# A state-space, attention and feed-forward kernel: side work reordered between stages, and stages begun earlier

**Profiler page.** How to read it: one execution, slowest core, us unless ns; L and a number is a source line. 1 busy time by engine, 2 the same in 40 slices (tenths; PEclk the granted TensorE clock), 3 DMA queues, 4 the chain that set the end, 5 groups by cost and what they waited for, 6 DMA issues and landing times. The chain is left out here.

```text
span 478.6 us, 4884 instructions
## 1 busy us (share of the span) xinstructions
PE 381.1 (80%) x1392; PEld 217.0 (45%) x1392; DVE 370.0 (77%) x626; ACT 261.1 (55%) x460; POOL 261.9 (55%) x273
## 2 busy tenths in 40 slices
PE   1969966969997674846998878987779788799784
PEld 1324422524442223633455435643357666387663
DVE  5899779976598946455999999999928984255466
ACT  2366797743758454625665545444527783433573
POOL 5828847855388793041888767777744605000340
PEclk9979978998998689789999989999979995999989
DMA  6244423340014250000122160000000000000001
GB/s 184 62 118 152 135 91 133 132 131 1 0 49 147 74 176 8 0 0 0 49 84 88 45 170 7 2 0 0 0 1 1 23 0 22 1 2 1 0 1 44
DMA packets 18026, 25.53 MB, mean 53 GB/s; under 512 B 2192, under 2 KB 7120, under 8 KB 18000
## 3 DMA queue, kind: packets, MB, share of 16 engines
q1 hardware_dynamic: 18000, 25.23, 17.3%
HBM read 23.92 MB, written 1.31 MB: 53 GB/s over the span
## 5 line engine op out<-in xcount | busy, mean ns | idle before, releaser
L498 POOL TENSOR_TENSOR prod<-hs,c_all 128x512 f32<-128x512 f32 x128 | 163.3, 1297 | 75.5 <-DVE hs L975 48.0
L1303 PE MATMUL ps<-prod,ident 128*128 128x512 f32 x256 | 133.1, 643 | 8.7 <-DVE y L994 4.6
L679 ACT ACTIVATE ps<-delta,a_sb 128x512 f32<-128x512 f32 x128 | 87.9, 691 | 68.1 <-DVE hs L975 67.3
L958 DVE TENSOR_TENSOR dbu<-ps,du 128x512 f32<-128x512 f32 x112 | 72.0, 677 | 15.9 <-PE ps L1297 15.7
L975 DVE TENSOR_TENSOR_SCAN hs<-ps,state,dbu 128x512 f32<-128x512 f32 x64 | 78.2, 1264 | 6.1 <-issue 6.1
L975 DVE TENSOR_TENSOR_SCAN hs<-ps,dbu 128x512 f32<-128x512 f32 x64 | 74.5, 1204 | 7.6 <-issue 5.4
L1303 PEld LDWEIGHTS ps<-prod,ident 128*128 128x128 f32 x256 | 50.8, 202 | 58.9 <-issue 38.4
L449 POOL TENSOR_TENSOR rstd<-var_eps,minus_half 128x4 f32<-128x4 f32 (+1 forms) x15 | 16.3, 1089 | 101.0 <-DVE var_eps L847 96.6
L1297 PE MATMUL ps<-b,bsel 96*128 96x512 bf16 x64 | 25.7, 402 | 37.1 <-DVE dbu L958 36.0
L1364 PEld LDWEIGHTS ps<-w_sb,u 128*128 128x128 f32 x256 | 35.7, 208 | 19.2 <-DVE u L1025 13.2
L1356 PE MATMUL ps<-xnT,w_sb 128*128 128x512 f32 x64 | 38.9, 704 | 7.0 <-DVE y L994 2.4
(11 more groups left out here) (126 smaller groups left out, 526.2 us busy)
## 6 DMA issues: line engine op xcount, KB each, us to landing
c_all<-bc_scratch SPq DMA_DIRECT2D x32, 512.0 KB, 3.7
b_rows<-bc_scratch SPq DMA_DIRECT2D x4, 1024.0 KB, 8.6
out_dram<-x_tok SPq DMA_DIRECT2D x4, 256.0 KB, 2.3
x_tok<-ttn_a_hidden_states_dram SPq DMA_DIRECT2D x2, 256.0 KB, 2.8
hs<-in_L_attn_a_conv_w_dram SPq DMA_DIRECT2D x1, 512.0 KB, 4.4
x_tok<-ttn_a_hidden_states_dram SPq DMA_DIRECT2D x1, 512.0 KB, 4.0
w_sb<-in_L_ffn_W_dram SPq DMA_DIRECT2D x2, 256.0 KB, 3.7
win_sb<-in_L_attn_a_W_in_dram SPq DMA_DIRECT2D x1, 256.0 KB, 3.5
```

Of the source, the lines that this page charges most:

```text
L498: g.tensor_tensor(prod[:, sl, :], hs[:, sl, :], c_row, ALU.mult).then_inc(prod_ready, 1)
L679: s.activation(ps[:, DA + h, :], delta[:, b, h, c * CH:(c + 1) * CH], ACT.Exp, scale=a_sb[:, h, bass.ds(i * NPT + r, 1)]).then_inc(dA_read ...
L958: v_.tensor_tensor(dbu[:, (2 * r + h) % SLOTS, :], ps[:, BB, :], du[:, b, h, c * CH:(c + 1) * CH], ALU.mult)\
L1303: mm(ps[:, YY + h, :], ident[:, :], prod[:, (2 * r + h) % SLOTS, :], start=is0(i) and r == 0, stop=True, skip_group_check=True).then_inc(y ...
```

**Starting point.**

| | before |
|---|---|
| median of 3 runs | 480.39 us |
| profiled execution, its own time | 480.41 us |
| span of its trace | 478.6 us |
| PE busy | 381.1 us (80%) |
| DVE busy | 370.0 us (77%) |
| ACT busy | 261.1 us (55%) |
| POOL busy | 261.9 us (55%) |
| mean granted clock | 0.923 |

**Computes.**

```
x = x + mamba(layernorm(x))     # rmsnorm, W_in, causal depthwise conv, silu, selective scan, gate, W_out
x = x + ffn(layernorm(x))
x = x + attn(layernorm(x))
x = x + ffn(layernorm(x))

# mamba, per batch; 256 channels e, 16 states n
u      = silu(dwconv(x_in));  z from the other half of W_in
delta  = softplus(dt_lr @ W_dt + b_dt);  A = -exp(A_log)
h_t    = exp(delta_t * A) * h_(t-1) + (delta_t * u_t) * B_t       # the scan, over 1024 positions
y_t    = sum_n h_t[n] * C_t[n] + u_t * D;   out = (y * silu(z)) @ W_out

# attention, per batch: softmax over axis 1 (the query axis)
scores = q @ k.T / sqrt(128);  attn = softmax(scores, axis=1);  out_j = sum_i attn[i, j] * v_i

# ffn, 512 hidden
hidden = x @ W1 + b1
q      = hidden + phase_const * (w_imag * sin(theta + 0.1 * hidden)) * 0.1
out    = relu(q) @ W2 + b2
```

**Patch.** It has five parts.

1. Batch 0's scan: `x1` of batch 1 (eight tiles) and the second normalisation `xn` (eight tiles) go from ScalarE to VectorE, beside the two silu visits; batch 1's turns and convolution come some steps earlier, its `z` projections later, and two steps are left without side work. `du` of batch 1 is computed by GpSimd behind the scan's last product.
2. Scan to feed-forward, both times: the first `up` is issued ahead of the last scan step, in another bank; the table load comes behind the first `turns` and `whole_turns`, and the silu of `zs` of batch 1 at n = 4. The final `y_sum` is as before.
3. Feed-forward of batch 0: the output of the scan is added straight from PSUM, and the normalisation of the second half is done by VectorE at n = 3 (before, GpSimd). The `up` of units 4 and 5 of a block comes behind `half_turn`, and sine and relu of two units are placed earlier.
4. Feed-forward to batch 1's scan: the scan's first steps are issued ahead of the turns and of the projections to q, k and v, which come beside steps 0 to 3. Attention's eight key tiles are spread over the steps by `KEY`; the copy of each key tile to `kstat` is gone.
5. Batch 1's scan to the next feed-forward: `half_turn(4)` and the last `p_v` come ahead of the last scan step.

The diff, cut; most removed lines of the three loops over batch 1's scan are left out.

```diff
 DA, BB, YY, SIDE = 0, 2, 3, 5
-UP, SUM = (1, 2, 4), (0, 3)
...
-    [("x", 1, 1, 1), ("norm", 1, 4), ("root", 4), ("x1", 0, 6)],
-    [("x_out", 1, 1), ("z", 1, 0), ("z", 1, 1), ("xn", 1, 0)],
-    outs("z", 1) + [("silu", 1)],
-    [("xdb", 1), ("xn", 1, 2)],
-    [("xdb_out", 1), ("b3_high", 1), ("dt", 1, 0), ("dt", 1, 1), ("xn", 1, 4)],
-    [("softplus", 1), ("norm", 1, 5), ("b3_rest", 1)],
-    [("du", 1), ("b3_mid", 1), ("xn", 1, 6)],
-    [("b3_low", 1), ("turn", 2), ("turn", 3)],
-    [("turned", 2), ("turned", 3), ("x", 2, 0, 0)],
-    [("x", 2, 0, 1), ("x1", 1, 0)],
+    [("x", 1, 1, 1), ("x1", 0, 6)],
+    [("x_out", 1, 1), ("z", 1, 0), ("z", 1, 1)],
+    outs("z", 1) + [("silu", 1), ("norm", 1, 4), ("root", 4)],
+    [("xdb", 1), ("turn", 2)],
+    [("xdb_out", 1), ("b3_high", 1), ("turned", 2), ("dt", 1, 0), ("dt", 1, 1)],
+    [("softplus", 1), ("norm", 1, 5), ("b3_rest", 1), ("turn", 3)],
+    [("du", 1), ("b3_mid", 1), ("turned", 3), ("x", 2, 0, 0)],
+    [("b3_low", 1), ("x", 2, 0, 1)],
     [("x_out", 2, 0), ("x", 2, 1, 0)],
-    [("x", 2, 1, 1), ("x1", 1, 2)],
+    [("x", 2, 1, 1)],
     [("x_out", 2, 1), ("x", 3, 0, 0)],
-    [("x", 3, 0, 1), ("x1", 1, 4)],
+    [("x", 3, 0, 1)],
     [("x_out", 3, 0), ("x", 3, 1, 0)],
-    [("x", 3, 1, 1), ("x1", 1, 6)],
-    [("x_out", 3, 1), ("silu", 2), ("z", 2, 0), ("z", 2, 1)],
-    outs("z", 2) + [("z", 3, 0), ("z", 3, 1)],
-    outs("z", 3) + [("xdb", 2)],
+    [],
+    [("x", 3, 1, 1)],
+    [("x_out", 3, 1), ("silu", 2), ("x1", 1)],
+    [],
+    [("xdb", 2)],
     [("xdb_out", 2), ("xdb", 3)],
     [("xdb_out", 3), ("b3_high", 2), ("dt", 2, 0), ("dt", 2, 1)],
     [("dt", 3, 0), ("b3_rest", 2)],
     [("dt", 3, 1), ("softplus", 2), ("b3_mid", 2)],
     [("b3_high", 3), ("b3_low", 2)],
-    [("b3_rest", 3)],
-    [("du", 2)],
-    [("b3_mid", 3), ("half_turn", 0)],
-    [("b3_low", 3), ("half_turned", 0), ("du", 3)],
+    [("b3_rest", 3), ("z", 2, 0), ("z", 2, 1)],
+    outs("z", 2) + [("z", 3, 0)],
+    [("b3_mid", 3), ("z", 3, 1), ("half_turn", 0)],
+    outs("z", 3) + [("half_turned", 0), ("b3_low", 3)],
...
+KEY = (3, 7, 10, 14, 17, 21, 24, 27)
+PROJECT = 21
+def key_tile_at(m, after):
+    return KEY.index(m - after) if m - after in KEY else None
 NORM_PARTS = 3
...
+            def delta_u(k):
+                b = k // NCH
+                pool.wait_ge(side_copied, DONE["dt1", k])
+                g.tensor_tensor(du[:, b, :, cols(k)], delta[:, b, :, cols(k)], u[:, b, :, cols(k)], ALU.mult).then_inc(du_ready, 1)
             def beside(n):
...
+            delta_u(NCH)
             add_b2(1)
+            delta_u(NCH + 1)
             normalise(2)
             normalise(3)
...
+            for m in range(2 * NST):
+                products(NCH + m // NST, m % NST // NPT, m % NPT)
+                if m == 26:
+                    normalise(4)
+            normalise(5)
             for g_, following in ((2, ()), (3, (6,)), (4, (7,)), (5, (8, 9, 10)), (6, (11,)), (7, ())):
                 add_b2(g_)
                 for i in following:
...
                     s.activation(sn[:, U % SLOTS, :], part[:, U % SLOTS, :], ACT.Sin, scale=-2 * PI_LO).then_inc(sin_ready, 1)
                 for n in range(len(units) + 3):
+                    if n in late:
+                        sine(units[n - 1])
                     aside(n)
                     if n < len(units):
                         turns(units[n])
-                    if n >= 1 and n - 1 < len(units):
+                    if n >= 1 and n - 1 < len(units) and n not in late:
                         sine(units[n - 1])
                     if n < len(units):
                         whole_turns(units[n])
+                    if n == 0 and groups[0] < 6:
+                        silu_sin_tables()
             def qkv_copies(b, h):
                 copy_out(("qkv", (b, h)), [qT(b)[:, cols(h)], kT(b)[:, cols(h)], flat(vt[:, h * HT:(h + 1) * HT, :])])
...
             def aside(n):
-                if n == 3:
-                    mamba_out(1)
-                elif n == 4:
+                if n == 4:
+                    s.activation(zs[:, 1, :, :], zs[:, 1, :, :], ACT.Silu).then_inc(z_ready, 1)
                     half_turned(1)
-            silu_sin_tables()
             ffn((0, 1), aside)
             exp_tables()
-            half_turned(2)
-            qkv_copies(0, 0)
...
+            for m in range(2 * NST):
+                q, n = NCH + m // NST, m % NST
+                if n == 0:
+                    act.wait_ge(du_ready, q + 1)
+                decays(q, n // NPT, n % NPT)
+                if m == NST:
+                    last_states(q - 1)
+                if m == 0:
+                    half_turned(2)
+                elif m == 1:
+                    qkv_copies(0, 0)
+                elif m == 2:
+                    half_turned(3)
+                elif m == 3:
+                    qkv_copies(0, 1)
+                J = key_tile_at(m, 2)
+                if J is not None:
+                    probabilities(J, 0, SIDE, 1 if J else 0)
+                J = key_tile_at(m, 3)
+                if J is not None:
+                    pT_copy(J, 0, SIDE, SIDE + 1, 1 if J else 0)
+                if m == PROJECT + 1:
+                    mamba_out(NCH)
             half_turned(4)
             def aside(n):
-                if n == 2:
+                if n == 4:
                     half_turned(5)
-                elif n == 4:
+                elif n == 5:
                     mamba_out(2 * NCH - 1)
                 elif n == 7:
                     half_turned(6)
...
                 for k in parts:
-                    if k == 1 and i:
-                        dve.wait_ge(xn_ready, 2 * BATCH + i)
+                    earlier = [j for j in range(i) if HALVES[j][2] == h]
+                    if k == 1 and earlier:
+                        dve.wait_ge(xn_ready, 2 * BATCH + earlier[-1] + 1)
                     moments_part(k, b, lo, hi)
             def norm_step(b, p):
...
+                    normalise(b, xn, rstd2, 0, TILES, xn_ready, HT)
             def step(name, k, *args):
...
                     half_norm(k, args)
+                elif name == "x1" and k:
+                    dve.wait_ge(x1_scales, k + 1)
+                    for t in range(TILES):
+                        ins = v_.tensor_scalar(x_of(k)[:, t, :], x_of(k)[:, t, :], one_rstd[:, t:t + 1], minus_mean_rstd[:, t:t + 1],
+                                               ALU.mult, ALU.add)
+                    ins.then_inc(x1_ready, 1)
                 elif name == "b3_high" and k == 0:
                     dve.wait_ge(side_copied, DONE["xdb", k])
                     v_.tensor_copy(b3[:, b, cols(k)], b3_full(k)).then_inc(b3_high, 1)
...
             def add_mamba(q):
                 b, c = q // NCH, q % NCH
-                dve.wait_ge(side_copied, DONE["out", q])
                 dve.wait_ge(x1_ready, b + 1)
                 xs = flat(x_of(b)[:, TPC * c:TPC * (c + 1), :])
-                chain.link(v_.tensor_tensor(xs, y2[:, 0, :], xs, ALU.add))
+                if q == 1:
+                    dve.wait_ge(side_filled, DONE["out", q])
+                    src = ps[:, BANK[FIRST["out", q]], :]
+                else:
+                    dve.wait_ge(side_copied, DONE["out", q])
+                    src = y2[:, 0, :]
+                v_.tensor_tensor(xs, src, xs, ALU.add).then_inc(mamba_added, 1)
+                dve.wait_ge(mamba_added, q + 1)
+            def half_normalise(i):
+                _, b, h = HALVES[i]
+                root_known(ROOTS_FIRST + i)
+                dve.wait_ge(side_filled, turned_out(i))
+                normalise(b, xn, rstd, h * HT, (h + 1) * HT, xn_ready, HT)
             def ffn(groups, aside):
...
                 n_units = len(units)
+                late = (2, 4) if groups[0] < 6 else ()
                 for n in range(n_units + 4):
                     aside(n, 0)
                     if n >= 1 and n - 1 < n_units:
                         quantum(units[n - 1])
+                    if n in late:
+                        relu(units[n - 1])
                     aside(n, 1)
                     if n < n_units:
                         minus_part(units[n])
                     aside(n, 2)
-                    if n >= 1 and n - 1 < n_units:
+                    if n >= 1 and n - 1 < n_units and n not in late:
                         relu(units[n - 1])
                     aside(n, 3)
                     if n >= 4 and units[n - 4] % FC == FC - 1:
...
+                    if q and n == 9:
+                        add_mamba(q - 1)
                     beside(NST * q + n)
                     if q and n == 1:
                         gate(q - 1)
-                    if q and n == 8:
-                        add_mamba(q - 1)
                 if q < NCH - 1:
                     first_drive(q + 1)
             def aside(n, j):
-                if j:
-                    return
-                if n == 1:
```

(205 more changed lines are left out.)

29 lines of the change are left out of this document (6 added, 23 removed).

**Outcome.** Run time went down by 1.6%.

Median 472.11 us (four runs, 471.23 to 473.61) against 480.05 us before: ratio 0.984, interval 0.982 to 0.987. That is 7.9 us, where 25 us were forecast, and outside the range of 445 to 467 us. The profiled executions have spans of 471.8 us and 478.6 us, so the traces show 6.8 us of the gain; the profiled execution of the changed kernel was the slowest of its four (473.61 us).

A forecast was written before the change was run, and what follows sets the result against it. VectorE was taken to bound the kernel in both scans, idling at stage borders on chains through other engines. Gains of 5 + 3 + 8 + 5 + 4 = 25 us gave 455.4 us, range 445 to 467 us.

The forecast's parts named there:

- the split: Feed-forward of four groups: its split ups (units 4 and 5 coming later) were to cost 1 us.
- that scan's start: Feed-forward to batch 1's scan: only moments and first dbu need stand between; first scan near 212.5 us, 10 us gained.
- The border in front of the four groups: Batch 1's scan to next feed-forward: of waits of 4.01 and 3.97 us about 6 go, less 1 for split ups.
- Batch 0's scan: Filling VectorE's idle time with x1 and xn and relieving ScalarE gains perhaps 4 us net.
- Batch 0's border and feed-forward: Early first up, table load and silu moved behind: 5 us; shorter chain inside: 4 us less 1 for later ups.
- Batch 1's scan: 2 us given back, as turns and q, k, v load TensorE beside the first steps; VectorE bounds the rest.
- The rival of the forecast: TensorE limits both scans, early start lost to stalls, added VectorE work falls outside gaps: 484 us; slower given 0.04.

**Why the forecast had the direction right and the size wrong.**

**Main cause of the measured time.** The gain comes from starting batch 1's scan 12.5 us earlier (222.13 to 209.62 us), 8.6 us of it at the border where turns and q, k, v had stood ahead; with these put back ahead of the scan the kernel took 479.8 us, so the move alone is worth 7.7 us. The main loss is the split order of the second feed-forward block (the ups of its units 4 and 5 held back until the second half is turned): with only that undone the kernel took 465.4 us, 6.7 us less, 5.3 us of it in this stage. The forecast gave the split 1 us. By stages, the traces miss the forecast by 6.2 us at the border and block of four groups, 5.0 us in batch 0's scan, 3.0 us in its feed-forward, 3.0 us in batch 1's scan and 1.4 us at that scan's start.

**The border in front of the four groups (forecast: 5 us net, 6 won at the border less 1 for the split).** That the gate (VectorE's product of `y` and `zs` behind the scan) would come earlier was right: it comes 4.9 us behind the last scan, before 10.4 us. Wrong was the price of the ups of units 4 and 5. They were held back until a turn had been made behind the third down. In the first block that turn really depends on late data (the add of the scan's last chunk), but in the second its input was there as the block began. The wait ran through turn, copy, up, ScalarE and VectorE, one behind the other, 4.25 us at once and 6.5 us up to the first addition (24.8 us from the gate, before 18.3 us; without the split 19.7 us). In this bubble TensorE also fell to the lower clock: the granted clock was 0.98 from 350 to 354.2 us, where TensorE was busy for 1.79 us and stood idle for the last 2.04 us, and then 0.50 up to 357 us. The Trainium skill, on the page "TensorE: Matmul & The Clock Gate", section "What's actually happening", ties the lower clock to recent idleness of the array; the trace agrees with that direction. The clock is not the whole price: in the run with q, k, v ahead of batch 1's scan the same split order met a clock of 1.00 throughout and still took 23.6 us, 3.9 us more than without the split; 0.79 in eight microseconds of the bubble made it 24.8 us, and 0.50, in a run that only moved two key tiles, 27.5 us.

**Batch 0's scan (forecast: 4 us faster).** The step that failed was to take waits of VectorE as time to be won. VectorE's waits fell, but its busy time rose from 119.3 to 127.2 us (60.54 + 58.74 and 63.12 + 64.12), and the scan went from 139.3 to 140.2 us. The work that was moved had been put at 4 us; `x1` and `xn` alone took 3.1 and 3.5 us. The gap of a silu visit is as long as ScalarE's own work. In the changed trace:

```profile
113.98 3.10 DVE L898 TENSOR_SCALAR x_tok<-x_tok,one_rstd,minus_mean_rstd 128x128 f32<-128x128 f32 x8
116.00 1.28 ACT L569 ACT_TABLE_LOAD   x1
117.30 1.91 ACT L612 ACTIVATE u<-u 128x2048 f32<-128x2048 f32 x1
119.23 1.28 ACT L563 ACT_TABLE_LOAD   x1
120.52 1.30 ACT L660 ACTIVATE ps<-delta,a_sb 128x512 f32<-128x512 f32 x2
121.30 2.46 DVE L960 TENSOR_TENSOR_SCAN hs<-ps,state,dbu 128x512 f32<-128x512 f32 x2 [3.02 <-issue]
```

`x1` fills 3.10 us ahead of this scan, and the scan still waits 3.02 us for decays. Two loads and the silu last 4.5 us, and VectorE has no part in them. With all side work at its old places the scan took 139.3 us and the kernel 473.2 us, 1.1 us more than the changed kernel, which is within the spread of the two; no gain in the scan is seen. The Trainium skill ("ScalarE: Activation LUTs", section "What ACT_TABLE_LOAD costs") gives a load about 1283 ns and a drain of about 1380 ns on top; the trace has the 1.28 us, but the silu starts right behind it, at 117.30 us, and no drain is seen.

**Batch 0's border and feed-forward (forecast: 5 us at the border, 3 us inside).** Measured 5.0 us in all. The border came out as said: the gate starts 3.2 us behind the last scan, before 9.0 us. Inside the block nothing was won: gate to last addition takes 29.5 us, before 28.8 us. The wait in the middle did shrink, from 7.2 to 4.6 us, but VectorE had more to do, for which the forecast had no term: the normalisation (1.1 us) and a relu that took 2.57 us where others take 0.48 us. In the changed trace and, in the third row, in that of the run with all side work at its old places:

```profile
183.39 2.79 POOL L528 TENSOR_TENSOR du<-delta,u 128x1024 f32<-128x1024 f32 x1
183.90 2.57 DVE L1023 TENSOR_SCALAR u<-u,b_sb 128x512 f32<-128x512 f32 x1
187.19 0.47 DVE L1028 TENSOR_SCALAR u<-u,b_sb 128x512 f32<-128x512 f32 x1
```

The slow relu starts 0.5 us behind GpSimd's `du`, which the change had moved here, and ends 0.3 us behind it. With `du` back at its old place, beside the scan's last steps, the same relu took 0.47 us and gate to last addition 27.4 us, 2.1 us less, with the VectorE instructions around it unchanged; but the gate then came 6.7 us behind the last scan, so the old place is no better. The Trainium skill ("SBUF — State Buffer", section "SBUF: two separate sides") says that VectorE in some modes and GpSimd hold one pair of ports in turn; the two traces agree with that.

**Batch 1's scan (forecast: 2 us given back).** It gave back 5.0 us (126.5 to 131.5 us). VectorE's busy time did not grow (123.9 and 122.8 us), its waits did, as TensorE's busy time in this scan rose from 106.8 to 116.2 us, by the work that had moved in and by a lower granted clock (1.00 and 0.97 in the two chunks before, 0.94 and 0.95 after). Wrong was that VectorE simply bounds this scan: each B row is queued behind whatever stands ahead on TensorE. The first wait is in the third step, behind q, k and v at half clock (granted 0.50 from 209.62 to 217.5 us; TensorE had been busy for 0.98 of the 4.73 us ahead):

```profile
213.76 1.92 PE L1390 MATMUL ps<-xnT,wk_sb 128*128 128x512 f32 x2
215.47 1.91 PE L1395 MATMUL ps<-wv_sb,xnT 128*128 128x128 f32 x8
217.18 0.52 PE L1296 MATMUL ps<-b,bsel 96*128 96x512 bf16 x1
217.79 0.69 DVE L943 TENSOR_TENSOR dbu<-ps,du 128x512 f32<-128x512 f32 x1 [2.42 <-PE ps L1296]
```

Before the change such a pair took half as long, in the scan's first step:

```profile
223.36 1.02 PE L1384 MATMUL ps<-xnT,wk_sb 128*128 128x512 f32 x2
```

The first six steps take 25.6 us, before 23.2 us. Of the 5.0 us, 1.1 us went with the turns and the first q, k, v put back ahead of the scan (130.5 us), and another 2.5 us with attention's key tiles back at one in four steps and chunk 0's output projection two steps earlier (128.0 us). It does not belong to the two tiles at the chunk border; with those moved the scan took 131.9 us. How the 2.5 us divide over the tiles stays open. The last 1.5 us lie in the first step, which in that run took 7.2 us at a granted clock of 0.58 and before the change 4.4 us at 1.00; that the clock makes them is argued from these rows, as no run changed the clock alone.

**The rival of the forecast** (TensorE as the limit, 484 us) named a mechanism that was there in part, but at 5 us in one scan it did not outweigh the earlier start.

**What to carry to other kernels.**

A reordering that is right for one call of a shared stage has to be judged again for each call: hold work back only where its input is late. Idle time of the bounding engine can be won only if what ends it gets shorter; find what fills the gap on the other engine before filling it on this one. When side work is spread over the steps of a scan, the small matmul that feeds the next step has to stand ahead of it in TensorE's order.

**What was not expected of the hardware.**

The same bubble costs different amounts by the clock it meets: gate to first addition took 23.6 us at a granted clock of 1.00 in its middle, 24.8 us at 0.79 and 27.5 us at 0.50, with the same order of instructions in that block. The kernel that differed from the changed one in two steps of an earlier scan came out 4 us slower (2.8 us in the traces, 2.4 us of them in this block); its own executions ran from 472.5 us at a mean granted clock of 0.937 to 477.1 us at 0.919.

One float32 relu of VectorE over 128x512 took 2.57 us beside a GpSimd product over 128x1024 and 0.47 us with that product elsewhere.
